# Paired halves in narrow cross-attention and two-tile halves in one-head self-attention

**Profile.** One profiled execution on the slowest core, in us unless ns is written; L12 is line 12 of the kernel. 1 busy time (PEld: TensorE's weight loads), 2 busy tenths in 40 slices (PEclk: granted clock), 3 DMA queues, 4 the chain that ended last, 5 costly groups with the idle time before them and its releaser, 6 DMA issues.

```text
span 1447.7 us, 22409 instructions
## 1 busy us (share of the span) xinstructions
PE 1325.5 (92%) x9034; PEld 878.6 (61%) x9034; DVE 923.8 (64%) x1693; ACT 611.7 (42%) x894; POOL 59.6 (4%) x80
## 2 busy tenths in 40 slices
PE   5988899899999999999898999999999898896987
PEld 3456578355566555777583665665666587783553
DVE  5546621598888887446526988888882567624435
ACT  4612321366666665223105666666661235531302
POOL 0000000100000000000001000000000012310000
PEclk9997899999999999999979999999999889998998
DMA  5310136066767666720222776677687036650000
GB/s 200 124 59 1 59 127 252 15 214 208 218 208 215 215 202 210 269 88 2 91 88 67 211 217 219 203 219 218 196 256 260 31 118 235 237 194 1 1 1 15
DMA packets 106071, 215.85 MB, mean 149 GB/s; under 512 B 10864, under 2 KB 76528, under 8 KB 98544
## 3 DMA queue, kind: packets, MB, share of 16 engines
q1 hardware_dynamic: 104816, 206.03, 43.9%
q0 software_dynamic: 1152, 8.39, 1.6%
HBM read 146.74 MB, written 67.63 MB: 148 GB/s over the span
## 4 chain that ended last, share of the span: by engine, by line
PE 67%; DVE 18%; DMA 8%; ACT 3%; issue 2%; POOL 2%; SPq 1%; ACTq 0%; DVEq 0%; POOLq 0%
PE ps L238 25%; PE ps L1836 4%; DMA ring<-blocks 3%; PE ps L1849 3%; PE ps L1837 3%; PE ps L1838 3%; PE ps L1816 3%; PE ps L1850 3%; PE ps L1817 3%; PE ps L1819 3%; PE ps L1818 3%; PE ps L1822 2%; PE ps L1780 2%; DMA blocks<-wk 2%; PE ps L1870 2%
## 5 line engine op out<-in xcount | busy, mean ns | idle before, releaser
L619 ACT ACTIVATE wk<-ps,wk 128x1024 f32<-128x1024 f32 x128 | 142.8, 1116 | 190.7 <-DVE wk L1056 190.7
L1056 DVE TENSOR_REDUCE wk<-ps 128x1 f32<-128x1024 f32 x128 | 155.8, 1217 | 86.8 <-PE ps L1822 86.6
L628 ACT ACTIVATE wk<-wk 128x1024 f16<-128x1024 f32 x128 | 184.9, 1445 | 55.6 <-DVE wk L1063 52.8
L1069 DVE SCALAR_TENSOR_TENSOR wk<-wk 128x1024 f16<-128x1024 f32 x128 | 179.6, 1403 | 0.9 <-ACT wk L628 0.9
L1074 DVE STREAM_TRANSPOSE wk<-wk 128x1024 f32<-128x1024 f32 x128 | 156.9, 1226 | 0.1
L238 PE MATMUL ps<-wk,ring 128*128 128x128 f32 (+3 forms) x896 | 133.0, 310 | 11.0 <-DVE wk L1274 4.2
L238 PEld LDWEIGHTS ps<-wk,ring 128*128 128x128 f32 x896 | 115.3, 206 | 24.6 <-issue 12.5
L238 PE MATMUL ps<-ring,wk 128*128 128x256 f32 (+2 forms) x456 | 105.6, 384 | 4.2 <-DVE wk L1380 1.6
L1816 PE MATMUL ps<-ctx_T,ring 128*128 128x512 f16 x256 | 97.2, 380 | 3.6 <-DVE ring L1052 3.0
L1819 PE MATMUL ps<-ctx_T,ring 128*128 128x512 f16 x256 | 96.9, 379 | 0.0
L1818 PE MATMUL ps<-ctx_T,ring 128*128 128x512 f16 x256 | 96.9, 379 | 0.0
(11 more groups left out here) (343 smaller groups left out, 2219.3 us busy)
## 6 DMA issues: line engine op xcount, KB each, us to landing
blocks<-wk SPq DMA_DIRECT2D x512, 128.0 KB, 3.5
ring<-blocks SPq DMA_DIRECT2D x40, 1024.0 KB, 5.6
ring<-units SPq DMA_DIRECT2D x34, 1024.0 KB, 6.3
xn_both<-blocks SPq DMA_DIRECT2D x22, 1024.0 KB, 5.5
ring<-experts SPq DMA_DIRECT2D x16, 1024.0 KB, 6.1
ring<-context SPq DMA_DIRECT2D x16, 384.0 KB, 3.8
wk<-context SPq DMA_DIRECT2D x16, 384.0 KB, 3.4
wk<-blocks SPq DMA_DIRECT2D x2, 1024.0 KB, 4.9
```

Of the source, the lines that this page charges most:

```text
L619: ACTE.activation(blocks, bank(2 * (t % 2), 2, 4, 128), ACT.Exp, bias=WNM[:, t % 4:t % 4 + 1], accum_out=WRS[:, t % 4:t % 4 + 1]).then_inc ...
L628: ACTE.activation(weight_halves(t)[0], WXP[:, t % 2, :], ACT.Identity, scale=WRI[:, t % 4:t % 4 + 1]).then_inc(xa_PH, 1)
L1056: DVE.tensor_reduce(WNM[:, t % 4:t % 4 + 1], bank(2 * (t % 2), 1024), X, ALU.max, negate=True).then_inc(xa_max, 1)
L1069: DVE.scalar_tensor_tensor(low, WXP[:, t % 2, :], WRI[:, t % 4:t % 4 + 1], high, ALU.mult, ALU.subtract).then_inc(xa_PL, 1)
```

**Old kernel.**

- median of three runs: 1448.9 us (1446.99 to 1454.51)
- the profiled execution, its own time: 1449.55 us
- its span: 1447.7 us
- mean granted TensorE clock: 0.958
- PE busy: 1325.5 us (92%)
- DVE busy: 923.8 us (64%)
- ACT busy: 611.7 us (42%)
- chain that ended last: PE 67%, DVE 18%, DMA 8%, ACT 3%

**Computes.**

```python
# layers 0 and 9: x is (8, 64, 256), ctx is (8, 1024, 192)
q = ln(x) @ Wq + bq;  k = c @ Wk + bk;  v = c @ Wv + bv    # layer 9: c = ln(ctx)*g + b, then @ Wo + bo
x = x + softmax(q @ k.T / sqrt(256)) @ v
# layers 7 and 10, layer 7 with a causal mask
q, k, v = ln(x) @ Wq, ln(x) @ Wk, ln(x) @ Wv
x = x + (softmax(mask(q @ k.T) / sqrt(256)) @ v) @ Wo
```

**Patch.** In `narrow`, TensorE alternates the two sequences of a tile, matmul by matmul, in the scores and in the product with the context. The product has two PSUM banks in turn, and the transposes of its result use banks 7 and 1. ScalarE takes the 128-row half of those transposed results and, in layer 9, the copies of the values; the value and output projections are made tile by tile and stand between transposes and products of later tiles. In `self1` every step is done for two tiles at a time, the copies are split between ScalarE and VectorE by halves, and the filler matmuls are gone.

```diff
@@ narrow_scores (TensorE)
-                    par, n = part // 2, part % 2
-                    b = 2 * i + par
...
-                    mm(o, NCR[:, q], ONES16, True, False)
-                    mm(o, NAH[:, 0, q], CT[:, 0, kk], False, False)
...
+                    n = part // 2
+                    for p in range(3 * (part % 2), 3 * (part % 2) + 3):
+                        for par in range(2):
+                            b = 2 * i + par
...
+                            ins = mm(o, rows, keys, p == 0, p == 5)
@@ attend (TensorE)
-                    for par in range(2):
-                        o = bank(6, 2 * DC, rows=half(par))
-                        for n in range(KT):
...
+                    o = (bank(z_bank(i), 2 * DC, rows=half(0)), bank(z_bank(i), 2 * DC, rows=half(1)))
+                    for n in range(KT):
+                        a, z = hi_columns(n // GROUP)
+                        for par in range(2):
+                            kt = (2 * i + par) * KT + n
+                            mm(o[par], PTH[:, i % 2, n, 64 * par:64 * par + 64], CN[:, kt, :], n == 0, False)
+                        for par in range(2):
+                            kt = (2 * i + par) * KT + n
+                            ins = mm(o[par][:, a:z], PTL[:, i % 2, n, 64 * par:64 * par + 64], CN[:, kt, a:z], False,
+                                     n == KT - 1)
@@ narrow (TensorE), the end of layer 9
+                    value(0)
+                    attend(3)
+                    bias(0)
+                    ztrans(2)
+                    value(1)
+                    out(0)
+                    ztrans(3)
+                    value(2)
+                    bias(1)
+                    out(1)
+                    value(3)
+                    for i in (2, 3):
+                        bias(i)
+                        out(i)
@@ self1 (TensorE)
-                keep_clock(16, 1)
...
+                for p in range(2):
+                    project(wq, 2 + p, p)
+                    project(wkk, 4 + p, p)
+                scores(0)
+                values(0)
+                scores(1)
+                values(1)
+                turn(0)
+                turn(1)
+                attend(0)
+                attend(1)
+                pe.wait_ge(s1_act, 6 * k + 6)
+                out(0)
+                out(1)
+                pe.wait_ge(s1_dve, 4 * k + 4)
+                out(2)
+                out(3)
@@ self1 (VectorE)
+                keys(0)
+                keys(1)
+                masked(0)
+                masked(1)
+                soft(0)
+                soft(1)
```

More of the change, by code:

```diff
@@ L105, in build @@
         na_ones, na_q, na_qs = sem("na_ones"), sem("na_q"), sem("na_qs")
-        na_v, na_vs = sem("na_v"), sem("na_vs")
+        na_v, na_vs, na_ZTa = sem("na_v"), sem("na_vs"), sem("na_ZTa")
         sa_P, sa_PT, sa_S, sa_T = sem("sa_P"), sem("sa_PT"), sem("sa_S"), sem("sa_T")
@@ L112, in build @@
         sa_cleared, sa_y, sa_ys = sem("sa_cleared"), sem("sa_y"), sem("sa_ys")
-        s1_P, s1_PT, s1_S, s1_T = sem("s1_P"), sem("s1_PT"), sem("s1_S"), sem("s1_T")
+        s1_P, s1_S, s1_T = sem("s1_P"), sem("s1_S"), sem("s1_T")
         s1_d, s1_exp = sem("s1_d"), sem("s1_exp")
-        s1_o, s1_os = sem("s1_o"), sem("s1_os")
-        s1_qks, s1_qkv, s1_vs = sem("s1_qks"), sem("s1_qkv"), sem("s1_vs")
+        s1_o = sem("s1_o")
+        s1_act, s1_dve, s1_qkv = sem("s1_act"), sem("s1_dve"), sem("s1_qkv")
         comb_T, comb_Ts, gathered, rk_diag = sem("comb_T"), sem("comb_Ts"), sem("gathered"), sem("rk_diag")
@@ L425, in build, with z_bank @@
         AT_Q, AT_A, AT_S = 0, 3, 7
+        def z_bank(i):
+            return 0 if i % 2 else 6
         block = ctx.enter_context(nc.Block())
@@ L707, in spread, with ztrans, value @@
                         .then_inc(na_PTH, 1)
+                def ztrans(i):
+                    act.wait_ge(na_ZT, 4 * k + i + 1)
+                    if k == 0:
+                        ACTE.copy(NZT1[:, 128 * i:128 * i + 128], bank(7, 128)).then_inc(na_ZTa, 1)
+                    else:
+                        ACTE.activation(NZT1[:, 128 * i:128 * i + 128], bank(7, 128), ACT.Identity,
+                                        scale=C("L3x_g2")[:, 0:1], bias=C("L3x_b2")[:, 0:1]).then_inc(na_ZTa, 1)
+                def value(i):
+                    if k == 1:
+                        act.wait_ge(na_v, i + 1)
+                        ACTE.copy(NV[:, :, 128 * i:128 * i + 128], bank(2 + i % 2, 2, 128)).then_inc(na_vs, 1)
                 for i in range(NT):
+                    if i == NT - 1:
+                        spread(i - 1)
                     if k == 1 or i >= 2:
                         narrow_exp(k, i)
-                    if i >= 1:
+                    if 1 <= i < NT - 1:
                         spread(i - 1)
-                spread(NT - 1)
+                ztrans(0)
+                spread(3)
+                ztrans(1)
+                value(0)
[4 more added lines that the diff above has]
+                value(3)
             def self16(k):
@@ L817, in self1, with queries, exp, values @@
             def self1(k):
[L818 to L827, removed]
+                def queries(p):
+                    act.wait_ge(s1_qkv, 6 * k + 2 * p + 1)
+                    ACTE.copy(SQ[:, :, 256 * p:256 * p + 256], bank(2 + p, 2, 256)).then_inc(s1_act, 1)
+                def exp(p):
+                    act.wait_ge(s1_d, 2 * k + p + 1)
+                    e = SS[:, 2 * p:2 * p + 2, :]
+                    ACTE.activation(e, e, ACT.Exp, scale=D ** -0.5).then_inc(s1_exp, 1)
+                def values(p):
+                    act.wait_ge(s1_qkv, 6 * k + 5 + p)
+                    ACTE.copy(SV[:, 2 * p:2 * p + 2, :], bank(6 + p, 2, D)).then_inc(s1_act, 1)
+                queries(0)
+                queries(1)
+                exp(0)
+                exp(1)
+                values(0)
+                act.wait_ge(s1_T, 2 * k + 1)
+                ACTE.copy(SPT[:, 0:2, :], bank(4, 2, 128)).then_inc(s1_act, 1)
+                values(1)
+                act.wait_ge(s1_o, 2 * k + 1)
+                ACTE.copy(SO[:, :, 0:256], bank(2, 2, 256)).then_inc(s1_act, 1)
             layernorm(0)
@@ L959, in _ @@
             narrow(1)
-            act.wait_ge(na_v, 1)
-            ACTE.copy(NV[:, 0, :], ps[:, 0, :]).then_inc(na_vs, 1)
             layernorm(10)
@@ L1200, in normalise @@
                     dve.wait_ge(na_Z, t + 1)
-                    link(DVE.tensor_scalar(XZ[:, i % 2, :], bank(6, DC), recip, None, ALU.mult))
+                    if i >= 2:
+                        dve.wait_ge(na_ZT, t - 1)
+                    link(DVE.tensor_scalar(XZ[:, i % 2, :], bank(z_bank(i), DC), recip, None, ALU.mult))
                     for c, at in ((slice(128, DC), DC), (slice(0, 128), 256)):
                         z = XZ[:, i % 2, c]
-                        DVE.scalar_tensor_tensor(z, bank(6, c.stop - c.start, at=at), recip, z, ALU.mult,
+                        DVE.scalar_tensor_tensor(z, bank(z_bank(i), c.stop - c.start, at=at), recip, z, ALU.mult,
                                                  ALU.add).then_inc(na_Zs, 1)
@@ L1211, in ztrans @@
                     c = slice(128 * i, 128 * i + 128)
+                    o = bank(1, 128, rows=slice(0, D2))
                     if k == 0:
-                        DVE.tensor_copy(NZT1[:, c], bank(7, 128)).then_inc(na_ZTs, 1)
-                        DVE.tensor_copy(NZT2[0:D2, c], bank(7, 128, rows=slice(0, D2), at=128)).then_inc(na_ZTs, 1)
-                    else:
[L1216 to L1219, removed]
+                        DVE.tensor_copy(NZT2[0:D2, c], o).then_inc(na_ZTs, 1)
+                    else:
+                        DVE.tensor_scalar(NZT2[0:D2, c], o, C("L3x_g2")[0:D2, 1:2], C("L3x_b2")[0:D2, 1:2],
                                           ALU.mult, ALU.add).then_inc(na_ZTs, 1)
@@ L1235, in narrow @@
                         spread(i - 1)
+                    if i >= 3:
+                        ztrans(i - 3)
                     if k == 1 or i >= 1:
                         narrow_split(k, i)
-                    if i >= 3:
-                        ztrans(i - 3)
                     if i >= 2:
                         normalise(i - 2)
[L1242 to L1247, removed]
+                spread(3)
+                ztrans(1)
+                normalise(2)
+                normalise(3)
+                ztrans(2)
+                ztrans(3)
             def self16(k):
@@ L1363, in self1 @@
             def self1(k):
[L1364 to L1378, removed]
@@ L1379, in self1, with keys @@
-                dve.wait_ge(s1_o, 1 + k)
-                DVE.tensor_copy(SO[:, 1, :], ps[:, 3, :]).then_inc(s1_os, 1)
+                mask = C("bcausal" if k == 0 else "bfull").unsqueeze(1).to_broadcast([128, 2, 128])
+                spread = lambda a: a.unsqueeze(2).to_broadcast([128, 2, 128])
+                def keys(p):
```

(192 more changed lines are left out.)

**Estimate beforehand.** The prediction took TensorE to bound the narrow cross-attentions. Savings on scores, product, tails and self-attentions came to 46 us gross, less 8 us given back, for a forecast of 1411 us, range 1396 to 1428.

**Effect.** The kernel now needs 3.3% less time.

The kernel with the change takes 1401.63 us in the median of four runs (1395.42 to 1408.14), against 1449.7 us before (four runs, 1446.99 to 1454.51): a ratio of 0.9665, 95% interval 0.9609 to 0.9722. That is 48 us less. The profiled execution is the longest of the four, 1408.14 us with a span of 1406.3 us.

The account below looks back on a forecast made before the run.

Parts of the forecast that it names:

- its main mechanism: Scores and product of the narrow cross-attentions: neighbouring matmuls of 64 output rows overlap when they write opposite halves.
- The factor carried over from another stage: f32 matmuls alternating halves take 1.95 us against 3.62 us, 0.54 of the time; f16 matmuls were assumed to overlap likewise.
- 17 us for six tiles of scores: Narrow cross-attentions: overlapping scores save 2.8 us on each of six tiles, 17 us.
- 13.5 us for eight products: Narrow cross-attentions: the overlapping product of weights and context saves 1.7 us on each of eight tiles, 13.5 us.
- The give-back of 8 us: Narrow stages: 8 us lost again, as the softmax chain, transposes and copies end TensorE's waits and gaps can drop the clock.
- the first two score tiles lie in the context loading, where I count nothing: First two score tiles, inside the context loading: no saving was counted.
- The tails: Value and output projections tile by tile hide behind the last tile's softmax and product: about 6 us second stage, 3 first.
- The self-attentions: Two one-head self-attentions: halves lay the softmax over scores and values, an estimated 3.5 us each, 7 us for two.
- The risk named for it: Tails and self-attentions: gaps without filler matmuls halve the clock; part of a slower case costing about 12 us, 1461 us.
- The way to slower that the prediction named: f16 matmuls don't overlap and gaps without filler halve the clock: about 12 us, 1461 us; slower by over 0.5%: 0.03.

**Why the prediction was right, and where its terms were off.**

The prediction was 1411 us with a range of 1396 to 1428, and 1401.63 us were measured. Its direction, its main mechanism and its range held; the sum was 10 us short, and one of its terms, put at nothing, was plainly wrong.

**The main cause of the gain is that matmuls of 64 output rows that alternate between the two halves of the rows run two at a time.** With this order alone in the kernel before, the two narrow stages lose 29.2 of their 172.3 us and the kernel takes 1422.4 us (1444.6 before in the same runs); with it taken out of the changed kernel they are 30.5 us longer than with it, and the kernel takes 1430.4 us. A tile's scores fell from 6.1 to 3.07 us and its product from 3.65 to 2.15 us. That the halves do it, and not the banks, is shown twice. In a kernel whose scores alternate banks within one half, twelve matmuls take 2.82 us and not 1.53, and the two stages are 17.2 us longer than in the changed kernel. And in the changed kernel the neighbours that overlap add into one and the same bank, in opposite halves of its rows. Of the 3.03 us that a tile's scores lost, 0.46 come from something the prediction did not name: the new order has half as many changes between matmuls of 33 and of 128 input rows. The page "TensorE: Matmul & The Clock Gate" of the Trainium skill, section "Why this matters for your kernels", says of matmuls with few output columns of the array that each goes to its own group of columns by the PSUM partition where its output starts, and that they then run concurrently. The trace agrees: twice the matmuls in the same 1.53 us.

**The factor carried over from another stage.** The prediction took 0.54 from f32 matmuls that alternate halves in the wide attention (1.95 against 3.62 us; its 16 matmuls are 16 records, thus eight matmuls, which leaves the ratio as it is). The f16 scores came to 0.50 and the product to 0.59. Its 17 us for six tiles of scores are 18.2 us by the rows (6 times 3.03), its 13.5 us for eight products are 12 us (8 times 1.5): 30.5 forecast, 30.2 found.

**The give-back of 8 us was nearly right, 6 us.** Counted from the transposes of the first tile in layer 0, and from the first scores in layer 9, to the reciprocal root of the next layer, the new order alone saves 10.0 and 14.2 us, 24.2 of the 30.2 us of matmul time. The rest became waits on the chain of maximum, exponentials and subtraction. The other thing that the give-back was for, a falling clock, did not happen in the changed kernel: from those two starts to the ends of both stages its granted clock was 1.00. The chain that ended last in the changed kernel shows where the waits are. At the start of the second stage it leaves TensorE for 9.4 us (1322.24 to 1331.68) and runs through VectorE (`DVE`) and ScalarE (`ACT`), once for the first tile and once for the second; it comes back with the second tile's transposes (start us, us, what).

```profile
1319.09 3.16 PE ps L238 x24
1322.24 0.02 issue
1322.27 1.23 DVE wk L1217
1323.50 0.03 issue
1323.52 1.20 ACT wk L695 x2
1324.73 1.01 ACT wk L700
1325.74 0.02 issue
1325.76 1.23 DVE wk L1227
1326.99 1.14 DVE wk L1217
...
1330.40 1.24 DVE wk L1227
1331.63 0.05 issue
1331.68 1.07 PE ps L2034 x16
1332.75 5.15 PE ps L238 x56
```

From there to the end of the stage it is TensorE again: after the change the stage is still bound by it, and only its start by the chain.

**The step that failed is "the first two score tiles lie in the context loading, where I count nothing".** The transposes of the first tile, the first work behind the loading, start at 54.48 us in the changed kernel and 53.78 us with the new order alone. In the four traces whose scores do not alternate halves they start at 58.22, 59.31, 59.47 and 59.49 us. So some 4 to 5 us were saved there. In the traces the last score groups of the loading run back to back with transposes of the context, and there a shorter group shortened the loop. The prediction gave no reason for its nothing.

**The tails were under-sized.** The prediction gave the value and output projections made tile by tile 9 us (6 in the second stage, 3 in the first). With the old matmul order they bring 3.1 and 7.9 us (11.0) from the same starts, and on top of the new order 4.2 and 8.7 (12.9). In the kernel that has the new order but the old tails, TensorE waits 1.17 us for VectorE's normalisation ahead of each of the last two tiles' transposes. Then it makes the values of all four tiles in one piece, 5.40 us for eight matmul records, with both copies behind it. Part of that piece ran at half clock: the granted clock over it was 0.69, and eight records of the same size took 3.70 us earlier in the kernel before. With the tile-by-tile tail the eight records for one tile take 1.06 us, 4.2 us in all, and from the last product to the end of the second stage TensorE no longer waits:

```profile
1345.47 2.15 PE L238 MATMUL ps<-ctx_keys,wk 128*64 128x384 f16 x32
1347.55 0.69 PE L238 MATMUL ps<-ring,cst 1*128 1x256 f32 x2
1348.18 0.33 PE L2062 MATMUL ps<-cst,wk 128*128 128x128 f32 x1
1348.34 0.27 PE L2063 MATMUL ps<-cst,wk 128*64 128x128 f32 x1
1348.45 1.06 PE L238 MATMUL ps<-wk,ring 128*128 128x128 f32 x8
1349.34 1.03 PE L238 MATMUL ps<-ring,wk 128*128 128x256 f32 x4
```

In the first stage the new order alone also had its output projection partly at half clock (5.41 us for 16 records, 3.73 in the kernel before). So of the 12.9 us some 3.4 are clock, 1.7 in each stage, and the other 9.5 are the overlap that the prediction had at 9. The clock part is not wholly the tails' doing: with the old tails the output projection of the first stage ran at full clock in one of three traces, the kernel before. That kernel lost 1.6 us to half clock elsewhere, in the first two score groups behind the loading (2.60 and 2.04 us for 1.53), and that is in the 3.1 us above. Behind the first transposes and the first scores of the two stages all three kernels with the new tails had a granted clock of 1.00.

**The self-attentions brought 10.0 us where 7 were forecast.** Each lost 5.0 us. These lines of TensorE show it, first the kernel before, then the changed one, both in layer 7:

```profile
1130.04 3.62 PE L1719 MATMUL ps<-cst 128*128 128x512 f16 x16
...
1134.76 0.66 PE L2269 MATMUL ps<-cst,wk 128*128 128x128 f32 x4 [1.10 <-DVE wk L1377]
...
1136.09 2.05 PE L238 MATMUL ps<-wk 128*128 128x128 f32 x16 [0.68 <-ACT wk L825]
...
1138.92 3.72 PE L238 MATMUL ps<-ring,wk 128*128 128x256 f32 x16 [0.78 <-DVE wk L1380]
```

```profile
1121.24 0.44 PE L2379 MATMUL ps<-cst,wk 128*128 128x128 f32 x2 [0.69 <-DVE wk L1420]
...
1122.23 0.44 PE L2379 MATMUL ps<-cst,wk 128*128 128x128 f32 x2 [0.55 <-DVE wk L1420]
```

Under the softmax the kernel before had 3.62 us of filler and 1.10 us of waiting; with halves TensorE waits 0.69 and 0.55 us. That is 3.5 us, the size the prediction gave to this step. The other 1.5 us it left out: the waits of 0.68 and 0.78 us for copies ahead of the product and the output projection are gone, as the copies too are made by halves. The risk named for it, that the clock falls once the filler matmuls are gone, did not come: the changed kernel's two self-attentions ran at a granted clock of 1.00. With the halved self-attention alone in the kernel before, the stage behind the first of them took 162.67 us against 164.04, so nothing was given back there either. The second took 26.65 us in that kernel, with the clock at 0.71 in its first 6 us, but there it had fallen already in the narrow stage ahead.

Summed by the same parts the change brought 24.2 (order) + about 4 (loading) + 12.9 (tails) + 10.0 (self-attentions), some 51 us, against the prediction's 30.5 - 8 + 0 + 9 + 7 = 38.5. The touched stages show 50.1 us and the medians 48.

**The way to slower that the prediction named, f16 matmuls that don't overlap and a falling clock, did not occur in either part.** Even with the old order, thus without the overlap, and everything else of the change the kernel was faster than before, at 1430.4 against 1444.6 us (ratio 0.979 to 0.993).

**What to carry to other kernels.**

When matmuls with 64 output rows follow each other in the same half of the rows, try to interleave two independent series whose outputs start at rows 0 and 64: here that took 0.50 of the time for 512 columns and 0.59 for the product. Look in the same trace for a group that already does so and take its rate. When a stage is bound by one engine, count the gain in every loop where that engine runs back to back, also where the work stands inside another stage's loop; and expect a tail made tile by tile to pay more once the engine's own work has shrunk.

**What the runs showed of the hardware.**

**A change between matmuls of 33 and of 128 input rows costs about 0.12 us here.** Six f16 matmuls of 512 columns are 1.28 us at 2.4 GHz, and a group with two such changes takes 1.53 us. Of twelve matmuls in one half, the two of 33 rows take 0.54 us (0.43 of columns), the ten others 2.28 (2.13). The page "TensorEngine Tiling (Array Packing)" of the Trainium skill, section "Tiling Modes", says that a change of the tiling mode drains TensorE. These rows agree with that; no run here shows that the drain is the cause.

**An untouched stage took 55 to 65 us, longer where the granted clock was lower.** The mixture-of-experts stage of layer 5 took 63.29 us before, 63.28 after, and 65.21, 63.28, 55.19 and 55.99 in the four experiments (old matmul order, new order alone, alternating banks, halved self-attention alone), with a granted clock of 0.84, 0.84, 0.79, 0.81, 0.99 and 0.95. From the windows, first before, then with alternating banks:

```profile
694.41:757.70 63.29, 57.00 (x336) 46.53 (x334) 25.51 (x78) 7.75 (x12) 1.51 (x3) 0.84 0.27 102
```

```profile
679.76:734.95 55.19, 48.90 (x338) 39.35 (x338) 25.64 (x78) 7.75 (x12) 1.51 (x2) 0.99 0.32 117
```

In the trace of before the clock of this stage stood at 1.00 for its first 36 us and at 0.50 in a window near its end, where TensorE was busy for 7.67 of 9.05 us. What decides whether it falls there was not tried. The second wide attention, also untouched, took 356.46 to 362.05 us with TensorE busy for 346.8 to 348.3 us; in the longer case the weight loads of the product waited 10.2 us for the turned weights to land, against 6.6 us in the shorter one. So single times of this kernel differ by some 10 us for reasons outside the change, and the parts of the change are better read from its stages.
